# Wide cross scores formed once and turned by transposes, fillers without companions, first transfers in another order

## The edit

In the wide cross attentions (layers 0 and 2, 32 groups of four heads) the scores are formed once, with the queries on the partitions. VectorE subtracts the maximum out of PSUM ("less"), ScalarE takes the exponential in place, VectorE sums ("total") and inverts ("inverse"), GpSimd multiplies ("scale"), TensorE transposes each 128x77 block ("turn"), and ScalarE copies the transposed blocks to the same buffer ("keep"); "values" follows, and a copy ("keep_heads") stands for the division. "rows", "shift", the second scores, "norm", "log", "recip" and "heads" are gone there. The low part of the wide cross queries is formed on GpSimd and no longer on VectorE.

The companions are removed everywhere, and the measure by which "warm" matmuls are inserted counts with other weights. Two matmuls of a constant tile run before anything has landed. The first transfers are split and spread over two queues in another order. Some products of constants (a part of the modulations, the folded bias, the context's mean and projection) wait until the values of the first group.

```diff
+def turned_unit(pl, G, old2, p, key, tt):
+    a, red = G.a, G.maxima[-1]
+    red.frees = []
+    less = pl.add("less", "dve", key + 0.02, 740, [red], G=G, p=p)
+    less.frees, less.fill, less.red = [red.fill], red.fill, red
+    ex = pl.add("exp", "act", key + 0.03, 580, [less], G=G, p=p, t=0)
+    total = pl.add("total", "dve", key + 0.04, 707, [ex, old2 and old2.turned.get((p, "scale"))], G=G, p=p)
+    inverse = pl.add("inverse", "dve", key + 0.05, 110, [total], G=G, p=p)
+    scale = pl.add("scale", "pool", key + 0.06, 1450, [inverse], G=G, p=p)
+    turn = pl.add("turn", "pe", tt, 8 * 109, [scale], banks=2, G=G, p=p)
+    keep = pl.add("keep", "act", tt + 0.01, 905, [turn], G=G, p=p)
...
+def turned_values(pl, G, units, t1):
...
+    V = pl.add("values", "pe", t1 + 1.0, 1780, [G.probs[0, 0], G.probs[1, 0], G.v, old], mode="col", banks=2, G=G, t=0)
...
+    G.heads = G.norm = pl.add("keep_heads", "act", t1 + 2.0, 905, [V, pl.out_free[m]], G=G)
...
-LEAD_NARROW = 18.0
-LEAD_NARROW_CROSS = 10.0
-LENGTH = {"L0s": 31.0, "L0c": 11.5, "L1s": 12.5, "L1c": 6.5, "L2s": 28.0, "L2c": 11.0, "L3s": 12.5, "L3c": 6.5}
+LEAD = {"L0s": 31.0, "L0c": 9.0, "L1s": 18.0, "L1c": 10.0, "L2s": 28.0, "L2c": 9.0, "L3s": 18.0, "L3c": 10.0}
+LENGTH = {"L0s": 31.0, "L0c": 11.0, "L1s": 12.5, "L1c": 6.5, "L2s": 28.0, "L2c": 10.0, "L3s": 12.5, "L3c": 6.5}
...
+    pl.later = [x for x in pl.steps if x.kind == "mods" and x.chunk == 2] + [fold, mean, kv]
...
+    for st in pl.later:
+        st.need.append(pl.groups[0].valued)
...
-    if st.mode == "row32":
-        return (0.75 if st.beside is not None else 0.5) * st.ns
-    if st.a is not None and st.a.cross and st.kind in ("scores", "values", "norm", "v"):
+    if kind == "ctx_mean" or kind == "ctx_var" or kind == "ctx_kv":
+        return 500.0
+    if kind in ("max", "scores", "spread") and not a.wide:
+        return 106.0 if not a.cross and kind != "spread" else 213.0 if not a.cross else 64.0
+    if a is not None and a.cross and kind in ("max", "scores", "values", "norm", "v", "turn"):
         return 0.6 * st.ns
-    return st.ns
+    return 0.96 * st.ns
...
-LOAD_PARTS = {"first": 7, "x0": 1, "x1": 1, "x2": 1, "x3": 1, "w0qk": 1, "rope": 1, "w0v": 1, "w0o": 8, "mod_w": 2,
+LOAD_PARTS = {"first": 6, "w0qk0": 1, "x0": 1, "x1": 1, "x2": 1, "x3": 1, "w0qk": 1, "rope": 1, "w0v": 1, "w0o": 8, "mod_w": 2,
...
+                pe.wait_ge(unread_made, 1)
+                for _ in range(2):
+                    nc.tensor.matmul(banks[:, BANKS - 1, :], hidden[:, 3, 0:P], hidden[:, 3, :], start=True, stop=True)
...
-                    if st.beside is not None:
...
-                        nc.tensor.matmul(banks[:, st.beside, :].rearrange("p (k c) -> p k c", c=P), ident[rows, :],
-                                         ident[rows, :].unsqueeze(1).broadcast_to([32, 4, P]), start=True, stop=True)\
-                            .then_inc(company, 1)
...
+                    elif kind == "turn":
+                        if fresh("pe", st.scale):
+                            pe.wait_ge(*done(st.scale))
+                        for j in range(2):
+                            for q in range(QT):
+                                last = nc.tensor.transpose(banks[0:NC, st.bank + j, q * P:(q + 1) * P],
+                                                           probs[:, st.less.slot, j, q * NC:(q + 1) * NC], ident32[:])
...
-                act.dma_start(wide_self[:, 0:2048], self0_in[:, 0:2048]).then_inc(sems["w0qk"], 16)
-                act.dma_start(wide_cross[:, 4096:5120],
-                              kept_in[:, KEPT_AT["rope_c"][0]:KEPT_AT["rope_c"][0] + 2 * N]).then_inc(sems["rope"], 16)
+                landed = sems["first"]
+                act.dma_start(ident[:], ident_in).then_inc(landed, 16)
+                act.dma_start(mod_b[:], mod_b_in).then_inc(landed, 16)
+                act.dma_start(vec[:], vec_in[:, 0:VECS_HELD]).then_inc(landed, 16)
+                whole, src = (t[:, 0:2048].rearrange("p (k n) -> p k n", k=2) for t in (wide_self, self0_in))
+                act.dma_start(whole[:, :, 0:256], src[:, :, 0:256]).then_inc(sems["w0qk0"], 16)
+                act.dma_start(whole[:, :, 256:1024], src[:, :, 256:1024]).then_inc(sems["w0qk"], 16)
```

More of the change, by code:

```diff
@@ L91, in __init__ @@
         self.rope = self.layer == 0
+        self.turned = self.wide and self.cross
         self.keys = NC if self.cross else N
@@ L107, in __init__ @@
         self.par = n % 2
-        self.maxima, self.scored, self.probs = [], [], {}
+        self.maxima, self.scored, self.probs, self.V, self.turned = [], [], {}, [], {}
+        self.parts = self.rows = None
 class Step:
@@ L224, in split_wide @@
         hi = pl.add("hi", "act", key + 0.03, 70 + n * 0.95, [add, *hold], G=G, a=a, s=s)
-        lo = pl.add("lo", "dve", key + 0.04, 70 + n * 1.15, [hi, add], G=G, a=a, s=s)
+        if a.turned and cross_k is None:
+            lo = pl.add("lo_q", "pool", key + 0.04, 60 + n * 2.3, [hi, add], G=G, a=a, s=s)
+        else:
+            lo = pl.add("lo", "dve", key + 0.04, 70 + n * 1.15, [hi, add], G=G, a=a, s=s)
         rot.frees = [fill] if p else []
@@ L297, in make_groups @@
                 n += 1
-LANDED = {"first": 5.0, "x0": 6.0, "x1": 8.0, "x2": 9.0, "x3": 10.0, "w0qk": 9.5, "rope": 11.0, "w0v": 12.0, "w0o": 15.0,
-          "mod_w": 18.0, "ctx": 19.0, "fold_w": 20.0, "dsel": 24.0, "pick_in": 26.0, "w0cross": 40.0, "region": 60.0,
+LANDED = {"first": 5.2, "x0": 6.0, "x1": 8.0, "x2": 9.5, "x3": 11.0, "w0qk0": 7.5, "rope": 9.5, "w0qk": 12.0, "w0v": 14.0,
+          "w0o": 16.0, "mod_w": 18.0, "ctx": 21.0, "fold_w": 22.0, "dsel": 24.0, "pick_in": 26.0, "w0cross": 40.0, "region": 60.0,
           "l1w": 60.0}
@@ L488, in one_group @@
     before = pl.groups[n - 1] if n else None
-    lead = max(10.0, L) if a.wide and not a.cross else 13.0 if a.wide else LEAD_NARROW_CROSS if a.cross else LEAD_NARROW
+    lead = LEAD[a.name]
     if n < len(FIRST_SOONER):
@@ L496, in one_group @@
     if a.wide:
-        tp = max(tm - max(L, 9.0), pl.project_key)
+        tp = max(tm - (15.0 if a.turned else max(L, 9.0)), pl.project_key)
         pl.project_key = tp + 0.31 * lead
@@ L500, in one_group @@
         source = pl.h[s]
+        weights = sample_weights(pl, a, g)
         G.low = split_wide(pl, tp, a, s, "q", source, weights, G=G, unit=G.unit, hold=hold)
@@ L534, in one_group @@
         G.maxima.append(red)
+        if a.turned:
+            turned_unit(pl, G, old2, p, key, t0 + 0.5 * L * p)
+    if a.turned:
+        turned_values(pl, G, units, t0 + L)
+        return
     key = tm + 0.9 * span
@@ L564, in one_group @@
     narrow_second = not a.wide and g % 2 == 1
-    G.V = []
     if a.wide:
@@ L608, in one_group @@
         pl.vs_free[G.g % VALUE_SLOTS] = G.valued
+def turned_unit(pl, G, old2, p, key, tt):
[9 more added lines that the diff above has]
+    keep = pl.add("keep", "act", tt + 0.01, 905, [turn], G=G, p=p)
+    keep.frees = [turn]
+    total.old = old2.turned.get((p, "scale")) if old2 else None
+    for st in (ex, total, inverse, scale, turn, keep):
+        st.less, st.ex, st.total, st.inverse, st.scale, st.turn = less, ex, total, inverse, scale, turn
+    G.turned[p, "less"], G.turned[p, "scale"] = less, scale
+    G.probs[p, 0] = keep
+    G.scored.append(red.fill)
+def turned_values(pl, G, units, t1):
+    a = G.a
+    G.parts = G.maxima[-1]
+    old = heads_before(pl, G, 2)
+    V = pl.add("values", "pe", t1 + 1.0, 1780, [G.probs[0, 0], G.probs[1, 0], G.v, old], mode="col", banks=2, G=G, t=0)
+    V.old = old
+    G.V.append(V)
+    G.valued = G.holder = V
+    m = pl.turn("heads_out", OUT_SLOTS)
+    G.m = m
+    G.heads = G.norm = pl.add("keep_heads", "act", t1 + 2.0, 905, [V, pl.out_free[m]], G=G)
+    G.heads.frees, G.heads.hold = [V], pl.out_free[m]
+    project_out(pl, G, t1 + 2.0)
+    for u in units:
+        pl.unit_free[u] = [G.scored[-1]]
 def heads_before(pl, G, back):
@@ L634, in finish, with project_out @@
     pl.recip_free = G.heads
+    project_out(pl, G, tend)
+def project_out(pl, G, tend):
+    a, s, g = G.a, G.s, G.g
     if g % 2 == 0:
@@ L696 @@
 AHEAD, SPARE = 25.0, 2
-SOONER = {"values": -2.0}
+SOONER = {"values": -2.0, "less": 20.0}
 MOST_WAITING = {"max": 2, "scores": 1}
@@ L701 @@
 LIVELY = 0.45
-COMPANY = 0.8
 FF_URGENT = 30.0
@@ L712, in seen_at, with array_work @@
     return st.end + TAIL[st.eng] + SIGNAL.get((st.eng, eng), 100) + MARGIN
-def array_work(st, ns):
-    if st.kind in ("mods", "fold"):
-        return 0.05 * ns
-    if st.mode == "row32":
-        return (0.75 if st.beside is not None else 0.5) * st.ns
-    if st.a is not None and st.a.cross and st.kind in ("scores", "values", "norm", "v"):
+def array_work(st):
+    kind, a = st.kind, st.a
+    if kind in ("mods", "fold"):
+        return 0.05 * st.ns
+    if kind == "ctx_mean" or kind == "ctx_var" or kind == "ctx_kv":
[3 more added lines that the diff above has]
```

(88 more changed lines are left out.)

20 lines of the change are left out of this document (6 added, 14 removed).

## What the kernel has to compute

```python
def _attn(x, ctx, Wq, Wk, Wv, Wo, bo, heads):
    q = (x @ Wq).reshape(b, n, heads, -1)
    k = (ctx @ Wk).reshape(b, j, heads, -1)
    v = (ctx @ Wv).reshape(b, j, heads, -1)
    sim = jnp.einsum('bihd,bjhd->bhij', q, k) * scale
    attn = jax.nn.softmax(sim, axis=-1)
    out = jnp.einsum('bhij,bjhd->bihd', attn, v).reshape(b, n, -1)
    return out @ Wo + bo

h = _ada_ln(x, t, n1_w, n1_b)
x = _attn(h, h, q1, k1, v1, o1_w, o1_b, H) + x
h = _ada_ln(x, t, n2_w, n2_b)
x = _attn(h, context, q2, k2, v2, o2_w, o2_b, H) + x
h = _ada_ln(x, t, n3_w, n3_b)
x = _ff(h, ff_w1, ff_b1, ff_w2, ff_b2) + x
```

## Where the time went without the edit

| | |
|---|---|
| Time, median of 3 runs | 2173.07 us (2172.79 to 2174.14) |
| Profiled execution | 2170.79 us, span 2169.0 us |
| TensorE busy (weight loads apart) | 2045.5 us, 94% |
| VectorE busy | 1385.5 us, 64% |
| ScalarE busy | 1217.6 us, 56% |
| GpSimd busy | 645.9 us, 30% |
| Granted TensorE clock, mean | 0.988 |
| Chain that ended last: TensorE, VectorE, ScalarE | 57%, 6%, 6% |

### Profiler output for the unedited kernel

How to read it: one execution, slowest core, us unless ns; L and a number is a source line. 1 busy time by engine, 2 the same in 40 slices (tenths; PEclk the granted TensorE clock), 3 DMA queues, 4 the chain that set the end, 5 groups by cost and what they waited for, 6 DMA issues and landing times.

```text
span 2169.0 us, 34991 instructions
## 1 busy us (share of the span) xinstructions
PE 2045.5 (94%) x14646; PEld 748.9 (35%) x14646; DVE 1385.5 (64%) x1878; ACT 1217.6 (56%) x1535; POOL 645.9 (30%) x368
## 2 busy tenths in 40 slices
PE   6999999999999988889999999999999998888898
PEld 3333333333444322223333333333344442222232
DVE  5877787776777778885454445444434447888652
ACT  3444444444566577777654444444455554777775
POOL 2566666677222000000013544444520000000000
PEclk8999999999999899999999999999999999999999
DMA  7000000000100010000000000000000000000000
GB/s 196 1 1 1 1 1 1 1 1 1 40 1 1 18 39 1 1 1 2 1 15 1 1 1 1 1 1 1 1 1 1 1 1 1 1 1 1 1 6 15
DMA packets 29869, 19.81 MB, mean 9 GB/s; under 512 B 21072, under 2 KB 26896, under 8 KB 29200
## 3 DMA queue, kind: packets, MB, share of 16 engines
q1 hardware_dynamic: 29280, 15.47, 2.9%
q10 hardware_dynamic: 432, 2.10, 0.3%
HBM read 16.51 MB, written 1.05 MB: 8 GB/s over the span
## 4 chain that ended last, share of the span: by engine, by line
PE 57%; DVE 6%; ACT 6%; issue 2%; DVEq 0%; POOLq 0%; POOL 0%; ACTq 0%
PE banks L1441 8%; PE banks L1418 6%; PE banks L1398 6%; PE banks L1449 5%; PE banks L1333 5%; DVE neg_max L1827 4%; ACT probs L1641 4%; PE banks L1476 4%; PE banks L1494 4%; PE banks L1272 2%; PE banks L1501 2%; PE banks L1316 2%; PE banks L1458 2%; PE banks L1321 2%; PE banks L1424 2%
## 5 line engine op out<-in xcount | busy, mean ns | idle before, releaser
L1827 DVE TENSOR_REDUCE neg_max<-banks 128x2 f32<-128x1024 f32 (+1 forms) x640 | 711.4, 1134 | 297.7 <-PE banks L1398 296.2
L1641 ACT ACTIVATE probs<-banks 128x1024 f32<-128x1024 f32 (+1 forms) x640 | 644.6, 1021 | 403.7 <-PE banks L1424 307.7
L1939 POOL TENSOR_TENSOR probs<-probs 128x1024 f32<-128x1024 f32 x192 | 462.0, 2431 | 338.4 <-PE banks L1441 285.8
L1418 PE MATMUL banks<-qk 64*128 64x512 bf16 (+1 forms) x2048 | 310.6, 381 | 13.9 <-ACT probs L1641 6.7
L1398 PE MATMUL banks<-qk 64*128 64x512 bf16 (+1 forms) x2048 | 300.8, 381 | 15.6 <-DVE neg_max L1827 6.6
L1441 PE MATMUL banks<-probs,vs 128*32 128x512 f32 x2048 | 246.0, 597 | 0.5 <-ACT probs L1641 0.3
L1943 POOL TENSOR_TENSOR heads_out<-heads_out,recip 128x512 f32<-128x512 f32 x32 | 40.6, 1268 | 680.4 <-ACT recip L1659 680.4
L1929 POOL TENSOR_TENSOR rope_buf<-rope_buf 128x512 f32<-128x512 f32 (+1 forms) x104 | 128.5, 1253 | 238.1 <-DVE rope_buf L1778 238.1
L1418 PEld LDWEIGHTS banks<-qk 64*128 64x128 bf16 (+1 forms) x2048 | 87.1, 93 | 205.7 <-issue 81.1
L1398 PEld LDWEIGHTS banks<-qk 64*128 64x128 bf16 (+1 forms) x2048 | 91.6, 94 | 168.9 <-issue 39.3
L1765 DVE TENSOR_TENSOR rope_buf<-banks,wide_cross 128x1024 f32<-128x1024 f32 x96 | 113.6, 1218 | 38.9 <-PE banks L1333 38.5
(11 more groups left out here) (168 smaller groups left out, 2481.2 us busy)
## 6 DMA issues: line engine op xcount, KB each, us to landing
wide_cross<-cross_in SPq DMA_DIRECT2D x2, 1536.0 KB, 7.6
region<-kept_in SPq DMA_DIRECT2D x2, 768.0 KB, 4.3
wide_self<-self_in SPq DMA_DIRECT2D x1, 1536.0 KB, 6.6
wide_self<-self_in ACTq DMA_DIRECT2D x1, 1024.0 KB, 5.2
xs<-x_in SPq DMA_DIRECT2D x4, 256.0 KB, 6.9
wide_self<-self_in SPq DMA_DIRECT2D x16, 64.0 KB, 6.2
wide_cross<-cross_in SPq DMA_DIRECT2D x16, 64.0 KB, 7.4
out<-xs SPq DMA_DIRECT2D x4, 256.0 KB, 2.3
```

The source lines that it names most:

```text
L1418: last = nc.tensor.matmul(banks[0:nk, st.bank + j, :], k_side(G, st.p, kl)[rows, lo:lo + nk], q_side(G, st.p, ql)[rows, :], start=n == 0, ...
L1641: last = nc.scalar.activation(probs[0:a.nk, st.slot, :, :], banks[0:a.nk, st.fill.bank:st.fill.bank + 2, :], ACT.Exp, scale=a.scale)
L1827: last = nc.vector.tensor_reduce(to, src, AXIS_X, ALU.max, negate=True)
L1939: last = nc.gpsimd.tensor_tensor(so_far, so_far, probs[:, G.probs[st.p, st.t].slot, :, :], ALU.add)
```

## Forecast, written ahead of the run

TensorE was taken to bound the wide cross attentions (busy 137.38 of 140 us). 2173 - 31 (wide crosses) - 3 (start), with no net change in the narrow stages, gave 2139 us, between 2116 and 2168.

## On the chip

Faster: a run takes 0.63% less time than it did.

The changed kernel took 2157.97 us, median of 5 runs (2156.57 to 2163.11), against 2173.07 us (2172.72 to 2174.14): a ratio of 0.9937, 95% interval 0.9925 to 0.9949. It is 15.1 us faster, where 34 us had been forecast.

The account below looks back on a forecast made before the run.

Parts of the forecast that it names:

- without companions I expect no net change there, give or take 6 us: Narrow stages: VectorE busy 207.10 of 265 us, TensorE 233.44; removing companions changes nothing net, give or take 6 us.
- Wide crosses: Wide cross attentions: less TensorE time nets 0.8 to 1.6 us a group, 26 to 51 over 32 groups; 31 counted.
- four f32 matmuls of 512 columns: Wide crosses' transpose price: these took 1.98 us, so 128 columns take about 0.12 us and sixteen about 2.0 us.
- Start: First 20 us, with 8.73 us of TensorE work: fewer and smaller transfers ahead of it give about 3 us.
- The way to a slower kernel: Narrow stretch: granted clock falls from 0.96 to 0.8, costing 47 us, to about 2186 us; chance of slower 0.08.

## Afterwards

### Why the prediction was wrong

The change was forecast at 2139 us, 34 us faster; it came out 15.1 us faster.

**The main cause: a count that the change left out of step.** The planner, the program that fixes the order of the instructions, allows one pair of narrow scores to wait for ScalarE. It counts up when scores are issued and down when an exponential is. In the turned cross attentions there are exponentials without second scores, so 16 groups with two of them each leave the count 32 too low behind the first cross, and the limit never holds again in the narrow layers. Scores are then issued in runs (six score matmuls without a break at 942.33 us), they hold PSUM banks until ScalarE comes to them, and the maxima's matmuls come late: VectorE's reductions in the layer 1 self attention wait 35.2 us instead of 16.3. With one condition that leaves the turned groups out of the count ("the count mended" below) the kernel took 2134.41 us, ratio 0.9833 instead of 0.9937, which is 0.0104 of 2173 us, some 23 us. The other way round, the kernel before with only this limit void took 2186.83 us beside 2171.66, 15.2 us slower, and its reductions waited 34.6 us. The price of the void limit hangs on the companions: in the changed kernel with companions put back it was 12.3 us (2159.02 against 2146.76), without them some 23.

The Trainium skill (PSUM — Partial Sum Buffer, Specifications (TRN2)) gives 8 banks per partition; no row here shows their number.

**The step that failed: "without companions I expect no net change there, give or take 6 us".** The forecast looked at VectorE's and TensorE's busy times and at the granted clock of the narrow stages, and put their change at nothing when the companions go. In the traced executions the two stretches behind the wide crosses, which hold the narrow layers, took 10.8 and 11.7 us more; by the median it is an estimated 16 us (31.1 won in the traced crosses, 15.1 left of it). Two terms were missed. The void limit, which had no place in the forecast since it did not look at what the planner carries from one stage to the next, cost some 23 us. Taking out the companions, put at nothing, won 12 to 13 us, the new measure for fillers included (13.0 us in the kernel before, 12.4 with the count mended). With the limit void the second term is not there: putting the companions back changed nothing that can be measured (2159.02 against 2157.97 us). The traces show part of it: in the layer 3 self attention eight scores or more follow each other eight times without companions and four times with them, and it takes 206.2 and 197.0 us. Why the planner orders it so was not tried.

**Wide crosses: right in mechanism and size, one price by luck.** The forecast was 31 us, from TensorE's time for scores, sums and turned maxima against sixteen transposes of about 0.12 us in each group. The two cross stretches shortened by 15.7 and 15.4 us, and eight transposes took 0.94 us until the next step's matmul. But the 0.12 us was read from "four f32 matmuls of 512 columns" in 1.98 us, and these four are records of the trace, not matmuls: the projection they belong to issues two f32 matmuls for each group of four heads, and in layer 0 the trace has 64 records for 16 groups. By matmuls, 128 columns would cost 0.21 us (by the 0.43 us between two records' starts) to 0.25, and sixteen 3.4 to 4.0 us, as much as was taken off. A transpose leaves one record (512 for 32 groups of sixteen), so the misreading happened to give its price. The other engines had enough time to spare: in layer 0's cross VectorE is busy 182.82 of 252 us and GpSimd 152.94, up from 80.51 of 268 us; TensorE's idle time there grew by 6.1 us. By whole runs, crosses and first transfers together are worth 24.9 us, with the count mended and companions as before; in that kernel's trace the crosses win 31.0 us, while the start loses 3.1 and the stretch behind the last cross 6.7.

**Start: right in its place, not kept.** The first projection begins at 17.44 us instead of 20.74, which is the forecast 3 us. The changed kernel, then the kernel before:

```profile
15.64 1.96 PE L1363 MATMUL banks<-ln,flat 128*128 128x512 f32 x4
17.44 3.60 PE L1375 MATMUL banks<-hs,wide_self 128*128 128x512 f32 x8
```

```profile
20.74 3.60 PE L1333 MATMUL banks<-hs,wide_self 128*128 128x512 f32 x8
```

By the first addition of layer 0 self's last sample nothing is left of it in the profiled run (487.8 against 487.7 us), while the kernel with the count mended, with the same first transfers, is 3.7 us ahead there. In the five traced kernels that have the changed start, the granted clock between 25 and 130 us and the time of that addition go together, the lower the later: 0.95 and 483.8 us (companions put back), 0.93 and 484.0 (count mended), 0.90 and 487.8, 0.89 and 488.5 (fillers left out), 0.87 and 490.8 (count mended, companions put back). In the three with the old start they don't (0.90, 0.90 and 0.93; 487.7, 487.2 and 487.9 us). So the clock may have taken the 3 us back; it wasn't tried by itself.

**The way to a slower kernel: not taken.** It had the granted clock of the narrow stretch fall from 0.96 to 0.8 without companions. It was 0.97 in both narrow self attentions of the changed kernel, against 0.98 and 1.00 before, and in the kernel before with companions taken out the mean clock rose to 0.993 in the profiled run, from 0.988.

Step by step from the kernel before to the changed one it is 24.9 us won by crosses and transfers, 12.4 by taking out companions and some 23 lost by the void limit, which makes 14 us, against 15.1 measured. That these add up is no evidence, since each kernel of the chain is measured against the one before it; in another order the steps have other sizes (the void limit 12.3 us and the companions nothing). Without the void limit the kernel took 2134.41 us, close to the forecast 2139, but crosses and start gave less of it than forecast and the companions more.

### What to carry to other kernels

When a change removes one kind of step, look for every count, limit or buffer state that was kept in step by pairs of it; a planner runs on with a wrong count, and the loss shows in stages that the change never touched. If a stage that should be unchanged gets slower, compare its waits before and after: here one group's wait doubled (reductions on maxima), another's shrank (exponentials on scores), and their busy times stayed, which pointed to a lost order and not to lost speed. Before a row's time is divided by its count, hold the count against the program's: a row's four records were two matmuls here. And forecast a change to a schedule by stretches, since here the stretch it was made for came out as forecast and the sum did not. Where two parts of a change act on the same stage, undo each with the other present and with it absent; here their prices were 12 and 23 us for one, 12 us and nothing for the other.

### What the runs showed of the hardware that was not expected

The 167 filler matmuls cost less than they win: without them, in the same order of work, the granted clock of the narrow self attentions fell from 0.97 to 0.90 (a mean in which 1.00 is the level 2.4 GHz and 0.50 the level 1.2 GHz), and the kernel took 37.4 us more.

Transposes of f32 blocks of 128x77 have records of 277 ns on average, but follow each other at 0.12 us (eight in 0.94 us, until the next step's matmul starts). The Trainium skill (TensorE: Matmul & The Clock Gate, Part 4: PE-mode transpose) gives about 275 ns for one of 128x128 in bf16 in one kernel's context; the record's length agrees, though its type and shape differ; the pace in a row is more than twice as fast, and it is the pace that sets the price. A matmul of the program in f32 leaves two records, 0.43 us apart at 512 columns; such a transpose leaves one.

Companions, matmuls of the identity which ran on rows of the array that the real matmuls left free, cost 12 to 13 us all the same, as far as the new measure for fillers that went with their removal has no part in it. In the kernel before, their removal left the narrow self attentions at their length (192.2 and 191.0 us against 193.5 and 191.4). Yet 5.1 and 6.8 us of the 13.5 won in the traces lie in the two stretches behind the wide crosses (787.3 against 792.4 and 347.0 against 353.9 us), so most of the gain is in the rest of the narrow layers or at their edges; what part of it is the clock stays open.
